# Cross attention on TensorE: the context of a head group and the sums of its exponentials, next to each other in one head step

**Profiler page.** One profiled execution on the slowest core, in us unless ns is written; L12 is line 12 of the kernel. 1 busy time (PEld: TensorE's weight loads), 2 busy tenths in 40 slices (PEclk: granted clock), 3 DMA queues, 4 the chain that ended last, 5 costly groups with the idle time before them and its releaser, 6 DMA issues.

```text
span 388.0 us, 5237 instructions; the slowest of 8 cores (383.6 to 388.0 us)
## 1 busy us (share of the span) xinstructions
PE 366.6 (94%) x1894; PEld 283.7 (73%) x1894; DVE 278.2 (72%) x485; ACT 165.8 (43%) x310; POOL 125.7 (32%) x133
## 2 busy tenths in 40 slices
PE   6989799999999999979979999999999999999995
PEld 6867688988888886746545558445888888887994
DVE  2789654574484558697989968844779996776845
ACT  2483224343234311364545443861524664455710
POOL 4139600300010024245776763511744310000061
PEclk8999999999999999989979999989999999999999
DMA  7950140411404650044212351005020000000013
GB/s 191 325 179 1 18 160 0 133 46 12 166 2 135 186 133 23 22 101 155 63 44 62 83 167 27 3 9 209 0 69 0 1 3 0 0 2 0 2 41 108
DMA packets 12138, 27.88 MB, mean 72 GB/s; under 512 B 1937, under 2 KB 5138, under 8 KB 10706
## 3 DMA queue, kind: packets, MB, share of 16 engines
q1 hardware_dynamic: 12034, 27.17, 23.7%
q0 software_dynamic: 80, 0.39, 0.3%
HBM read 19.04 MB, written 2.10 MB: 54 GB/s over the span
## 4 chain that ended last, share of the span: by engine, by line
PE 71%; DVE 18%; DMA 3%; ACT 3%; issue 2%; POOL 2%; SPq 1%; DVEq 0%; ACTq 0%; POOLq 0%
PE psum L345 43%; PE psum L567 11%; PE psum L459 5%; DVE cmx L1234 4%; PE psum L520 3%; DMA f_v<-in_s_wqk 3%; PE psum L490 2%; PE psum L510 2%; PE psum L532 2%; DVE cmx_hl L1239 2%; DVE cmx_hl L1241 1%; PE psum L353 1%; DVE cwq L1174 1%; DVE stats L1133 1%; DVE zt L1145 1%
## 5 line engine op out<-in xcount | busy, mean ns | idle before, releaser
L1234 DVE TENSOR_REDUCE cmx<-psum 128x2 f32<-128x512 f32 x64 | 41.8, 680 | 8.8 <-PE psum L490 8.2
L997 ACT ACTIVATE f_v<-psum 128x512 f32<-128x512 f32 x64 | 34.7, 596 | 25.1 <-PE psum L510 25.1
L1289 DVE SCALAR_TENSOR_TENSOR f_zt<-psum,smalls,f_v 128x512 f32<-128x512 f32 x64 | 43.3, 742 | 0.0
L841 POOL TENSOR_TENSOR f_pt<-f_v 128x512 f32<-128x512 f32 x24 | 31.5, 1320 | 30.4 <-ACT f_v L997 16.6
L814 POOL TENSOR_SCALAR rstd<-mv 128x1 f32<-128x1 f32 x24 | 6.1, 256 | 103.1 <-DVE mv L1135 102.9
L490 PEld LDWEIGHTS psum<-keys,wv 97*128 97x128 f32 x128 | 22.6, 195 | 18.5 <-issue 14.8
L1022 ACT ACTIVATE f_zt<-f_zt 128x1024 f32<-128x1024 f32 x32 | 33.5, 1053 | 1.3 <-DVE f_zt L1289 1.3
L345 PE MATMUL psum<-zt,q 128*128 128x256 f32 (+2 forms) x192 | 34.1, 332 | 0.0
L490 PE MATMUL psum<-keys,wv 97*128 97x256 f32 x128 | 28.1, 306 | 4.7 <-DVE cmx L1234 4.5
L1015 ACT ACTIVATE f_p<-psum,smalls 128x512 f32<-128x512 f32 x16 | 11.0, 688 | 49.1 <-PE psum L345 49.1
L345 PEld LDWEIGHTS psum<-zt,q 128*128 128x128 f32 x192 | 29.6, 189 | 3.1
(11 more groups left out here) (150 smaller groups left out, 715.7 us busy)
## 6 DMA issues: line engine op xcount, KB each, us to landing
f_cwq<-in_classes SPq DMA_DIRECT2D x4, 1024.0 KB, 6.7
f_v<-in_s_wqk SPq DMA_DIRECT2D x4, 512.0 KB, 7.8
xs<-in_x SPq DMA_DIRECT2D x8, 256.0 KB, 10.7
wv<-p SPq DMA_DIRECT2D x16, 128.0 KB, 2.5
wv<-inv SPq DMA_DIRECT2D x16, 128.0 KB, 2.6
f_wv<-in_s_wvT SPq DMA_DIRECT2D x1, 1024.0 KB, 13.0
cross_keys<-inv SPq DMA_DIRECT2D x4, 256.0 KB, 6.1
keys<-cross_keys SPq DMA_DIRECT2D x4, 256.0 KB, 3.5
```

The costliest lines, as they stand in the source:

```text
L841: nc.gpsimd.tensor_tensor(cp_sum[:, j, :], cpT[:, n % 2, j, 0, :], cpT[:, n % 2, j, 1, :], ALU.add).then_inc(cp_added, 1)
L997: nc.scalar.activation(cpT[:, n % 2, j, c, :], stps[:, c, :], ACT.Exp, scale=cross_scale).then_inc(cp_done, 1)
L1234: nc.vector.tensor_reduce(cmx[:, k // 2 % 4, at:at + 2], sps[:, s, :].rearrange("p (a n) -> p a n", a=2), AX.X, ALU.max).then_inc(cmax_don ...
L1289: nc.vector.scalar_tensor_tensor(diff[:, u % 2, c, :], units.filled(dve, "rec", u, c), b2[:, e, c:c + 1], zf[:, blk, c, :], ALU.add, ALU.s ...
```

**Starting point.**

- measured: 391.57 us (median of 3)
- the profiled execution: 390.12 us
- span of its slowest core: 388.0 us (cores 383.6 to 388.0)
- busy TensorE / VectorE / ScalarE / GpSimd: 366.6 / 278.2 / 165.8 / 125.7 us
- L520, sums: 80 matmul records, in four head rows at once, 173.3 to 264.3 us
- L532, context: 128 matmul records, likewise, 176.6 to 266.0 us
- chain that ended last: TensorE 71%, VectorE 18%

**Reference program.**

```python
x = x + self_attention(layernorm(x))            # causal, one head of 512
# cross attention: 16 heads of 32; head h sees only the keys s with (s - h) % 4 == 0
scores  = einsum('bhtd,bhsd->bhts', q, k) * 32 ** -0.5
scores  = where((s - h) % 4 != 0, -inf, scores); padded keys -inf as well
attn    = softmax(scores, axis=-1)
context = einsum('bhts,bhsd->bhtd', attn, v)
x = x + context @ Wo + bo
x = x + base(layernorm(x)) + adapter of the expert whose auto-encoder rebuilds layernorm(x) best   # 8 experts
```

**Modification.** The context of group n - 1 is computed in step j = 1, ahead of the sums, and no longer in step j = 2. The other engines' order is as before. As the order of the two takes is exchanged, their places in the rotation of the four banks change too. The pair after the last group (sums, then context) stays.

```diff
                     if k in MAX_STEPS:
                         max_rows(MAX_STEPS[k])
                     if j == 1 and n >= 1:
+                        cross_times_v(n - 1)
                         sums(n - 1)
-                    if j == 2 and n >= 1:
-                        cross_times_v(n - 1)
                     if k in OUT_STEPS:
```

**After the run.** The kernel now needs 5.1% more time.

The changed kernel took 410.41 us, the median of ten runs (408.81 to 414.12); the kernel before took 391.61 us beside it, the median of all ten; the seven of them that are compared have a median of 390.71 us. The ratio is 1.051, 95% interval 1.047 to 1.056: slower by 19 to 20 us, outside the range that was predicted.

What follows compares the result with a forecast made beforehand. The prediction took TensorE and VectorE to limit the kernel in turns. From 391.0 us, less 1.7 for joining, plus 3 for starvation, plus 1 for banks, gives about 393; it predicted 392.5 us, range 389.3 to 395.5.

Steps and rivals of the forecast that it cites:

- What joining saves: Sums and context in one run take 2.72 us instead of 2.86; 0.25 us on each of seven pairs, 1.5 to 2 us.
- VectorE's starvation: In groups 1 to 3, the burst at j = 1 idles VectorE and delays the maxima's transpose, some 1.0 us per group.
- The banks: In steps 23 and 27 the new bank order makes TensorE wait for the context's normalising, some 1 us together.
- The other side: Slack in following steps, where queries keep TensorE 3 us, takes up VectorE's idle time; the saved changes remain: 389.5 us.

**Why the prediction was wrong.**

The prediction was 392.5 us, a little slower; measured were 410.4 us, 5.1% slower. The main cause is the new place in time. The context no longer runs in step 2 but in step 1, in one burst of 2.7 us with the sums; with that alone, every result in its old PSUM bank, the kernel took 404.5 us, 12.5 of the 19 to 20 us. The exchanged banks alone, with the old place in time, took it to about 398 us, the other 6. What the new place costs is mostly idle time of TensorE and VectorE waiting for each other, and in the smaller part a lower clock of TensorE.

**What joining saves: the run's length was right.** The forecast put the joined run at 2.72 us of TensorE instead of 2.86. The trace after has 2.71 us. That term, 0.15 us a pair with another 0.1 guessed for its entry and not measured by itself, was at best 2 us in all.

**VectorE's starvation: the step that failed, mechanism right, size wrong.** The forecast had VectorE idle during the burst and the transpose of the maxima "over 1 us" later, 1 us in each of three groups, 3 us in all. The transposes of steps 7, 11, 15 and 19 did wait 1.1 to 1.5 us each, where they had waited 0.4 us in all, so the single wait was sized a little low, and there was a fourth one (step 19) beyond the three groups. With the new place alone these waits for the split rose by 4.5 us over the whole stretch. Missing were further waits, for VectorE's inversion, its addition of an output projection and its row maxima, and for ScalarE's exponentials, so that TensorE's waits rose from 8.5 to 17.7 us: 9 us where 3 were forecast. The loss follows how much of the context is moved. With half of the context left in step 2 (a burst of 1.9 us) TensorE waited 12.3 us and VectorE 13.8 us for its scores, against 8.2 before and 18.3 with all of it drawn forward, and the kernel took 394 us. Whether the length of the burst or the work missing from step 2 does it was not separated.

**The granted clock: left out.** The forecast had no term for it. Behind the longer waits TensorE runs largely at the lower of its two levels (1.2 instead of 2.4 GHz). The queries that take 3.0 us took 5.25 and 4.58 us behind waits of 3.76 and 1.51 us, at a granted clock of 0.52 and 0.61. Over all cores the mean clock fell from 0.984 to 0.964; taken over the spans that is 385.8 x 0.016 = 6 us of lost full-speed time before and 405.4 x 0.036 = 15 us after, so at most 9 us of the loss, as some of that time passes while TensorE waits. In the kernel with only the place in time changed, two cores of one execution had nearly the same waits (17.7 and 16.9 us) and differed by 5.7 us in the stretch of the cross attention, at clocks of 0.90 and 0.95. And with matmuls of ones put into the waits the queries were back at 3.00 us. The Trainium skill, TensorE: Matmul & The Clock Gate, "HAM oscillation — how this bites in real kernels", says that gaps in TensorE's work can bring its clock down in the middle of a kernel; these rows agree, with 5.25 us in place of 3.0. The clock is still the smaller part. With only the place in time changed, the mean span over all cores rose by 12.2 us (387.3 to 399.5 us); the cores that kept a clock of 0.980 to 0.990 rose by 8.1 us (386.8 to 394.9), which leaves about 4 us that go with the clock. And with the waits filled the kernel still took 403.5 to 408.7 us. On three of eight cores a new wait of 4.6 to 4.7 us took what the clock had given, but the other five gained only 1 us (398.2 against 399.2 us), so a burst of queries at the lower level costs less than its extra length; why is open.

**The banks: one place missed, two mis-sized.** The forecast had TensorE wait for the context's bank in steps 23 and 27, "some 1 us together". The waits were 3.67 and 2.56 us. In step 7 a third one, of 3.76 us, had been overlooked: there a layer norm transpose stands between sums and maxima, so the queries of that step are already the fourth take after the context and need its bank. All three end with VectorE's normalising, which VectorE reaches only after the split, the inversion and two row reductions. With the banks exchanged and the old place in time they were 3.3 us in step 7 and 1.4 us in each of the other two, and the kernel lost 6 us where 1 was forecast.

**The other side.** The strongest way to a faster kernel assumed that the 3 us of queries would hide VectorE's idle time. They could not, since the transpose of the maxima stands in front of them and waits for the split. Placing the queries ahead of it in the kernel before cost 4 to 6 us on the slowest core, though, so this order is no free repair.

**What to carry to other kernels.**

Moving work on the leading engine is priced by what it had covered, not by the work. The context had kept TensorE busy in the step in which VectorE reduces, splits and inverts; drawn forward into a single burst it left first VectorE and then TensorE waiting. When results rotate through a few banks, an exchange of two takes is a change of its own: count four takes on from every moved result in every step that has extra takes, and compare with when its reader gets there. And on an engine whose clock can fall when it idles, take for each new wait the work behind it at half speed as an upper bound (5.25 instead of 3.0 us here): the clock did not fall behind every such wait, and what was regained did not all reach the total.

**What the hardware showed that was not expected.**

- A wait of 1.5 us was enough to be followed by the lower clock in some places and not in others: in the changed kernel the queries behind such a wait took 4.58 us at 200.80 us (granted clock 0.61), but 3.01 us at 216.01 and 2.99 us at 229.28 (1.00). Cores differ too: with only the place in time changed, the queries of steps 7 and 11 took 2.98 and 3.01 us on one core and 4.35 to 4.59 us on the other seven, behind waits of 1.1 and 1.5 us on all.
- A VectorE subtraction with two operands in SBUF, 0.68 us by itself, took 4.33 to 4.35 us on the slowest cores of three kernels, when GpSimd had element-wise operations queued back to back. In the kernel before, the two small instructions of one split took 1.18 and 1.21 us instead of 0.17, each ending together with a GpSimd addition. The Trainium skill, SBUF — State Buffer, "Who interferes with whom", says that a VectorE instruction with two SBUF inputs contends with a GpSimd instruction that reads SBUF, for ports that the two share under an exclusive lock. The 4.33 us, which end 0.55 us after GpSimd's queue, agree. They are longer than one of its instructions (1.27 us), so VectorE seems not to have got in between them. It occurred on only three of the eight cores of one execution with the waits filled, and on seven of eight in the kernel before with the queries drawn ahead.
